# Joined row maxima turned in squares of 32 before their transfer, and small whole-array products as two column tiles

### What does this kernel compute?

```python
x = L0_attn_X
xn = _layernorm(x, axis=-1)
# _L0_attn_ref(xn): n, s = 4, 1024
Q = (X @ Wq).reshape(n, s, NUM_HEADS, KEY_WIDTH)
K = (X @ Wk).reshape(n, s, NUM_HEADS, KEY_WIDTH)
V = (X @ Wv).reshape(n, s, NUM_HEADS, VALUE_WIDTH)
raw_attn = jnp.einsum('bshe,bthe->bsth', Q, K * inv_sqrt_d)
attn = jax.nn.softmax(raw_attn, axis=2)
A = jnp.einsum('bsth,bthe->bshe', attn, V).reshape(n, s, NUM_HEADS * VALUE_WIDTH)
s = X + jax.nn.gelu(A, approximate=False) @ Wpost
# _L0_ffn_ref(xn)
g = _silu(dequantised(xn) @ dequantised(weight).T + bias)
x = x + s * g
```

### What was edited?

The maxima of a stage are joined into the first 8 columns (head, query tile) of a tile of 128 x 32. VectorE transposes it in squares of 32 x 32 into `turned`, so that each partition holds 32 consecutive queries of one head and tile. `turned` is stored row by row, and the row loads read 16 pieces of 32 numbers for each head. Three kinds of product on the whole array (the transposes of x and of the quantised tiles, and the quantised product) become two products of 64 columns each, at column positions 0 and 64; the transposes are now products with the identity.

```diff
--- before.py
+++ after.py
@@ -22,9 +22,10 @@
     QT = HALF // P
     NB = S // P
     QBK = 4
+    SQ = 32
     LN_EPS, Q_EPS, Q_MAX, QB = 1e-5, 1e-30, 7.5, 32
 
-    max_d = nc.dram_tensor("max_scratch", (2, HALF // P, P), F32, kind="Internal").ap()
+    max_d = nc.dram_tensor("max_scratch", (1, P // SQ, SQ, SQ), F32, kind="Internal").ap()
     att_d = nc.dram_tensor("att_scratch", (NP, P, S), F32, kind="Internal").ap()
     x_t = x.rearrange("b (t p) d -> p (b t) d", p=P)
     out_t = out.rearrange("b (t p) d -> p (b t) d", p=P)
@@ -93,7 +94,8 @@
         k_lo_back = [sb(f"k_lo_back{z}", [P, S]) for z in (0, 1)]
         rows_back = [sb(f"rows_back{z}", [P, HALF]) for z in (0, 1)]
         first_rows = sb("first_rows", [P, HALF], F32R)
-        maxima = sb("maxima", [P, 2, QT])
+
+        maxima, turned = sb("maxima", [P, SQ]), sb("turned", [P, SQ])
         ones_r, minus_r = sb("ones_r", [P, P], F32R), sb("minus_r", [P, P], F32R)
         vals = [sb(f"vals{z}", [P, KT, P]) for z in (0, 1)]
         probs = [sb(f"probs{k}", [P, 2, HALF]) for k in range(KT)]
@@ -159,7 +161,8 @@
         first_filled = sem("first_filled")
         extra_filled, extra_read = sem("extra_filled"), sem("extra_read")
         peaks_filled, peaks_read = sem("peaks_filled"), sem("peaks_read")
-        maxima_ready, max_stored, max_loaded = sem("maxima_ready"), sem("max_stored"), sem("max_loaded")
+        maxima_ready, maxima_turned = sem("maxima_ready"), sem("maxima_turned")
+        max_stored, max_loaded = sem("max_stored"), sem("max_loaded")
         highs_ready, lows_ready = sem("highs_ready"), sem("lows_ready")
         scores_ready, probs_ready, probs_summed = sem("scores_ready"), sem("probs_ready"), sem("probs_summed")
         pv_done, acc_read = sem("pv_done"), sem("acc_read")
@@ -167,7 +170,7 @@
         stored = [sem(f"stored{k}") for k in range(HP)]
         block = ctx.enter_context(nc.Block())
 
-        N_SET = 8
+        N_SET = 9
 
         first = {("x", 0, 0): scores[0][:, 0, :], ("q", 0, 0): acc[:, :], ("k", 0, 0): extra[:, :],
                  ("x", 0, 1): scores[0][:, 1, :], ("q", 0, 1): scores[1][:, 0, :], ("k", 0, 1): scores[1][:, 1, :]}
@@ -233,15 +236,14 @@
 
 
             def turn_maxima(s):
-                sp.wait_ge(maxima_ready, s + 1)
+                sp.wait_ge(maxima_turned, s)
                 above(sp, max_loaded, 32 * (s - 1))
-                sp.dma_start(max_d.rearrange("h t p -> p (h t)"), maxima[:, :, :].rearrange("p h t -> p (h t)"),
-                             allow_slow_non_contiguous=True).then_inc(max_stored, 16)
+                sp.dma_start(max_d.rearrange("a g c q -> (a g c) q"), turned[:, :]).then_inc(max_stored, 16)
                 sp.wait_ge(max_stored, 16 * s)
                 above(sp, scores_ready, KT * (s - 1))
                 for h in (0, 1):
-                    sp.dma_start(max_rows[s % 2][h * DH:h * DH + 1, :].bitcast(F32),
-                                 max_d[h:h + 1, :, :].rearrange("a t p -> a (t p)")).then_inc(max_loaded, 16)
+                    row = max_rows[s % 2][h * DH:h * DH + 1, :].bitcast(F32).rearrange("p (t g q) -> p t g q", t=QT, q=SQ)
+                    sp.dma_start(row, max_d[:, :, h * QT:(h + 1) * QT, :].rearrange("a g t q -> a t g q")).then_inc(max_loaded, 16)
 
             load_next_x(1)
             for s in range(NS - 1):
@@ -333,7 +335,9 @@
                 w, filled = fill(use)
                 pe.wait_ge(xn_ready, half + 1 if b == 0 else 2 * b + 2)
                 for t in range(QT):
-                    last = nc.tensor.transpose(w[:, t * P:(t + 1) * P], xn[b][:, half * QT + t, :], ident[:, :])
+                    for h in (0, 1):
+                        last = mm(w[own[h], t * P:(t + 1) * P], xn[b][:, half * QT + t, own[h]], ident[:, :],
+                                  start=True, stop=True, tile_position=col[h])
                 last.then_inc(filled, 1)
 
             def sums(use):
@@ -357,12 +361,16 @@
                     pe.wait_ge(w_quantised, 1)
                 else:
                     is_read(pe, ("quant", use[1]))
-                nc.tensor.transpose(w[:, 0:P], src, ident[:, :]).then_inc(filled, 1)
+                for h in (0, 1):
+                    last = mm(w[own[h], 0:P], src[:, own[h]], ident[:, :], start=True, stop=True, tile_position=col[h])
+                last.then_inc(filled, 1)
 
             def ffn(use):
                 w, filled = fill(use)
                 is_read(pe, ("turn_x", use[1]))
-                mm(w[:, 0:D], quant_T[:, :], ffn_wT[:, :], start=True, stop=True).then_inc(filled, 1)
+                for h in (0, 1):
+                    last = mm(w[own[h], 0:D], quant_T[:, own[h]], ffn_wT[:, :], start=True, stop=True, tile_position=col[h])
+                last.then_inc(filled, 1)
 
             def run(use):
                 kind = use[0]
@@ -686,6 +694,7 @@
             for z in (0, 1):
                 gp.memset(max_rows[z][:, :].bitcast(F32), 0.0).then_inc(consts_set, 1)
             gp.memset(maxes[:, :, :], 0.0).then_inc(consts_set, 1)
+            gp.memset(maxima[:, :], 0.0).then_inc(consts_set, 1)
             gp.memset(exponent[:, :].bitcast(mybir.dt.int32), 0x7F800000).then_inc(consts_set, 1)
             gp.memset(eps[:, :], LN_EPS).then_inc(consts_set, 1)
 
@@ -850,8 +859,13 @@
 
             def join_maxima(s):
                 dve.wait_ge(peaks_read, 8 * s + 8)
+                joined = maxes[:, :, 0:QT] if s == 0 else maxima[:, 0:2 * QT].rearrange("p (h t) -> p h t", h=2)
+                v.tensor_reduce(joined, half_maxes[:, :, :, :], AX.X, ALU.max).then_inc(maxima_ready, 1)
+
+            def turn_squares(s):
+                dve.wait_ge(maxima_ready, s + 1)
                 above(dve, max_stored, 16 * (s - 1))
-                v.tensor_reduce(maxes[:, :, 0:QT] if s == 0 else maxima[:, :, :], half_maxes[:, :, :, :], AX.X, ALU.max).then_inc(maxima_ready, 1)
+                v.transpose(turned[:, :], maxima[:, :]).then_inc(maxima_turned, 1)
 
             def spread_first_rows():
                 is_filled(dve, ("turn", 0))
@@ -928,10 +942,13 @@
                         low(("q", n + 1, 0))
                     if r == 1 and even:
                         low(("k", n + 1, 0))
+                    if r == 1 and s > 0 and s + 1 < NS:
+                        turn_squares(s + 1)
                     for at in todo[2:]:
                         reduce_peaks(*at)
                     if r == 1 and s == 0:
                         join_maxima(1)
+                        turn_squares(1)
                     if r > 1 and half == 1:
                         quantise_tile(n, 2 * r - 3)
                     for at in INVERTED_BEHIND[half][r]:
```

### What did one profiled run look like?

The page is one execution under the profiler, slowest core; times in us unless marked ns, Lnnn a source line. Parts: engine busy times, 40 slices in busy tenths (PEclk is TensorE's granted clock), DMA queues, the critical chain, the costliest instruction groups (busy, mean ns, idle before and its releaser), DMA issues.

```text
span 1585.4 us, 25652 instructions
## 1 busy us (share of the span) xinstructions
PE 1478.5 (93%) x10117; PEld 784.4 (49%) x10117; DVE 1058.2 (67%) x1345; ACT 808.5 (51%) x1123; POOL 1147.8 (72%) x548
## 2 busy tenths in 40 slices
PE   5899999999999999999999989999999999999888
PEld 2454445554444445444444544444544444455478
DVE  6577767776777777667666767666766777776433
ACT  3354565454455565544455655554545555445454
POOL 1577778777877787777678777778767778877830
PEclk9999999999999999999999999999999999999999
DMA  2000001000000001000000000000000000001352
GB/s 72 1 8 8 15 14 28 15 8 14 15 8 15 14 15 22 14 15 8 14 15 15 8 14 8 15 15 14 8 15 8 1 2 1 2 1 54 134 183 72
DMA packets 91362, 35.91 MB, mean 23 GB/s; under 512 B 67438, under 2 KB 81518, under 8 KB 91244
## 3 DMA queue, kind: packets, MB, share of 16 engines
q1 hardware_dynamic: 91244, 34.28, 8.2%
HBM read 19.33 MB, written 14.94 MB: 22 GB/s over the span
## 4 chain that ended last, share of the span: by engine, by line
PE 52%; DMA 37%; DVE 9%; SPq 1%; issue 1%; ACT 1%; POOL 0%; ACTq 0%
DMA max_scratch<-maxima 30%; PE acc L427 14%; PE scores L411 11%; DMA max_rows<-max_scratch 7%; PE extra L314 7%; DVE half_maxes L849 6%; PE peaks L395 6%; PE scores L418 5%; PE extra L327 4%; PE scores L491 4%; DVE inv_sum L866 2%; PE extra L344 1%; SPq L243 1%; DVE maxima L854 1%; PE extra L365 1%
## 5 line engine op out<-in xcount | busy, mean ns | idle before, releaser
L734 POOL TENSOR_TENSOR prob_sum<-prob_sum,probs 128x1024 f32<-128x1024 f32 x384 | 912.6, 2377 | 288.7 <-ACT probs L606 260.5
L849 DVE TENSOR_REDUCE half_maxes<-peaks 128x2 f32<-128x1024 f32 x504 | 617.9, 1226 | 409.6 <-PE peaks L395 405.3
L606 ACT ACTIVATE probs<-scores 128x1024 f32<-128x1024 f32 x512 | 500.5, 1024 | 447.7 <-PE scores L418 447.6
L427 PE MATMUL acc<-probs,vals 128*64 128x512 f32 x2048 | 492.5, 602 | 0.0
L418 PE MATMUL scores<-max_rows,minus_r 64*128 64x512 f32 x1008 | 207.8, 408 | 76.0 <-DMA max_rows<-max_scratch 75.9
L427 PEld LDWEIGHTS acc<-probs,vals 128*64 128x64 f32 x2048 | 139.5, 139 | 257.7 <-issue 215.4
L866 DVE RECIPROCAL inv_sum<-inv_sum 128x128 f32<-128x128 f32 x256 | 240.2, 941 | 2.5 <-ACT inv_sum L590 2.5
L395 PE MATMUL peaks<-k_hi,q_hi 64*128 64x512 f32 x1008 | 228.8, 450 | 3.4 <-DVE half_maxes L849 3.4
L734 POOL TENSOR_TENSOR prob_sum<-probs 128x1024 f32<-128x1024 f32 x64 | 151.3, 2363 | 75.7 <-ACT probs L606 75.2
L411 PE MATMUL scores<-q_hi,k_lo 64*128 64x512 f32 x1024 | 205.2, 396 | 0.0
L411 PE MATMUL scores<-q_hi,k_hi 64*128 64x512 f32 x1024 | 204.8, 396 | 0.0
(11 more groups left out here) (152 smaller groups left out, 927.9 us busy)
## 6 DMA issues: line engine op xcount, KB each, us to landing
att_scratch<-att SPq DMA_DIRECT2D x48, 256.0 KB, 2.1
probs<-att_scratch SPq DMA_DIRECT2D x8, 512.0 KB, 9.2
xTs<-att_scratch SPq DMA_DIRECT2D x4, 512.0 KB, 5.9
out_dram<-xn SPq DMA_DIRECT2D x8, 256.0 KB, 2.2
max_rows<-max_scratch SPq DMA_DIRECT2D x126, 2.0 KB
x_in<-in_L_attn_X SPq DMA_DIRECT2D x3, 512.0 KB, 4.0
q_hi_back<-att_scratch SPq DMA_DIRECT2D x2, 512.0 KB, 5.6
q_lo_back<-att_scratch SPq DMA_DIRECT2D x2, 512.0 KB, 6.3
```

Of the source, the lines that this page charges most:

```text
L427: last = mm(acc[own[h], :], vals[(s // 2) % 2][:, j, own[h]], probs[j][:, h, :], start=(j == 0), stop=(j == KT - 1), tile_position=col[h])
L606: sa.activation(probs[j][:, :, :], scores[j % 2][:, :, :], ACT.Exp, scale=DH ** -0.5).then_inc(probs_ready, 1)
L734: gp.tensor_tensor(prob_sum[s % 2][:, :, :], before[:, :, :], probs[j][:, :, :], ALU.add).then_inc(probs_summed, 1)
L849: v.tensor_reduce(half_maxes[:, :, f // 2, f % 2], peaks[:, :, :], AX.X, ALU.max).then_inc(peaks_read, 1)
```

### What were the times without the change?

| what | value |
|---|---|
| time, median of 3 runs | 1590.45 us (1589.44 to 1594.27) |
| the profiled execution's own time | 1587.19 us |
| its span in the profile | 1585.4 us |
| mean granted clock of TensorE | 0.977 |
| TensorE busy | 1478.5 us (93%) |
| GpSimd busy | 1147.8 us (72%) |
| VectorE busy | 1058.2 us (67%) |
| ScalarE busy | 808.5 us (51%) |
| DMA packets under 512 B | 67438 of 91362 |

### Did it help?

Faster: a run takes 7.7% less time than it did.

The changed kernel takes 1468.01 us (median of 8 runs, 1466.75 to 1469.93); the kernel before took 1589.95 us in the same comparison. The ratio is 0.9229, 95% interval 0.9207 to 0.9251: 122 us faster. The forecast was 1512 us with a range of 1504 to 1530 us. The direction was right, and the gain was half as large again as forecast.

A forecast was written before the change was run, and what follows sets the result against it. The prediction took TensorE, busy 93% of the span, to bound the attention stages. From 1590.45 us it took 75.9 of waiting and about 4 of weight loads, added 2 for new waits: 1512 us, range 1504 to 1530.

The forecast's parts named there:

- the wait for the maxima rows would vanish whole: Attention stages: TensorE's wait for max_rows, 75.9 us in 42 of 63 stages, should go, rows arriving some 7 us earlier.
- the sum: Whole kernel: 1590.45 - 75.9 - about 4 of weight loads + 2 for new waits = 1512.5 us.
- The small addition for restarts: TensorE at the 42 max_rows waits: weight loads wait too, up to 0.15 us more each, about 4 us gained.
- The 2 us for new waits on VectorE and GpSimd: VectorE and GpSimd lose the pause that let them catch up; new waits add 2 us.
- The split of the small products: Small TensorE products as two tiles of 64 columns: worth little, between 3 us gained and 3 us lost.
- The way to a slower end: Maxima store and loads: pieces cost as much as the 4-byte store, wait stays, about 1600 us; chance of slower 0.02.

### Why the forecast fell short

**The main cause of the measured outcome.** The store of the joined maxima as 1,024 separate numbers took 9 to 12 us, so that TensorE waited for the maxima rows in 42 of 63 stages, and the longer of these waits were followed by stretches of TensorE at half clock. With only the transfer changed and the small products left whole the kernel took 1470.47 us against 1592.87 us (ratio 0.9228, 0.9211 to 0.9245); the change as a whole took 1468.01 us. The traces of before and of that kernel can be compared over one piece of the program, from the first store of maxima to the last projection of values: 1405.4 us (50.6 to 1456.0) against 1295.8 us (50.8 to 1346.6), 109.6 us less. It holds

- 70.1 us of recorded waiting (75.9 us in all, without the last two waits, 3.59 and 2.15 us, which lie behind it);
- 26 us at half clock: 54.6 us at 0.50, less 2.2 us that fell into the waits themselves, halved;
- 11 us of restarts: 40 waits at 0.27 us. At the wait that ended at 825.02 us the product started 0.16 us later than the recorded idle time of 2.40 us tells, and the next started 0.34 us behind it, not 0.23 us;
- 2 to 3 us that stay unexplained.

**That the wait for the maxima rows would vanish whole** was right. The store was put at 2 to 3 us and landed in 1.4 us (median; 4.6 us at the longest); the row went from 75.9 us in 42 stages to nothing. The transpose on VectorE was put at 0.2 us and took 0.21 us.

**The step that failed is the sum.** It priced a wait by its idle time and a small addition (75.9 and 4 us) and had no term for the granted clock, although the mean clock of 0.977 stood in the table: 2.3% of 1585 us, 36 us, of which the changed kernel kept 7. Those 29 us are the largest part of the 44 us between 1512 and 1468 us; 7 us more are restarts, 2 us new waits that did not come, 2.5 us the split, and some 3 us stay open. (Runs of the kernel before differ by their clock too: the one of 1587.05 us had 0.979, the one of 1598.08 us 0.974.) That the clock follows the waits, and not the reverse, is shown by putting waits back into the changed kernel, one run each: long ones (3.2 us on average in 63 stages) brought the clock to 0.932 and the time to 1778.46 us, short ones (0.67 us in as many stages) left the clock at 0.996 and brought the time to 1522.88 us.

**The small addition for restarts** was mis-sized. It was put at about 4 us in all (weight loads that wait too, up to 0.15 us each); the timeline gives 0.27 us per wait, 11 us. The kernel with 63 short waits gives the same 0.27 us in its timeline and 0.20 us per wait in its whole time.

**The 2 us for new waits on VectorE and GpSimd** did not come. The wait for the reduction of the peaks stayed at 3.4 us. GpSimd, busy 72% of the span before and 78% after, still kept up.

**The split of the small products** was put at between 3 us gained and 3 us lost. Alone it gained 7 to 14 us (ratio 0.9933, 0.9912 to 0.9953), in a kernel whose times spread over 9 us; about 5 us of that go with a mean clock of 0.978 for 0.975. With the new transfer in place it gained 2.5 us: about 4 us in the stages (1295.8 to 1292.0 us over the piece above), less 1.5 us at the start, where the first store comes at 52.3 for 50.8 us and the clock records have one more stretch of 3.4 us at 0.50. Whether that stretch comes from the split was not tried.

**The way to a slower end**, pieces of 128 bytes that cost as much as the 4-byte store, did not occur: 128 pieces landed in 1.4 us.

### What carries over to other kernels?

A wait of TensorE costs more than the idle time that the list of waits shows: look at the granted clock in narrow windows behind the longest waits, and add (1 - clock) times the span, less what fell into the waits themselves, as a term of its own. Waits of about 3 us in every stage cost half as much again as they recorded (310 us for 200 us); the same number of waits below a microsecond cost a third more (54.9 us for 42.2 us), and none of that was the clock's. A transfer that turns a small tile by addressing single numbers can be slow out of proportion to its bytes; a 0.2 us transpose on VectorE ahead of it shortened the store from about 11 to 1.4 us, even though it then moved four times the bytes.

### What did the runs show of the hardware that was not expected?

- TensorE's granted clock fell to 0.50 for 3.4 or 6.8 us at or just behind waits of 1.84 to 3.6 us, in a kernel in which TensorE was busy 93% of the span (15 times, 58.0 us; 15 of the 23 waits of that length, none of the 19 shorter ones). With waits of 3.2 us on average in 63 stages it fell 51 times, 225 us.
- It did not fall once in 63 stages with a wait of 0.67 us each.
- A restart behind a wait cost 0.26 to 0.27 us beyond the recorded idle time at each of 27 waits of 0.2 to 2.8 us and each of 63 waits of 0.67 us, all at the full clock (0.20 us net in the whole time of the latter kernel).
- A 4 KB store of 1,024 numbers took 9.2 to 12.2 us, a 16 KB store in 128 pieces 1.4 us (median, 4.6 us at the longest). The loads were issued 6.2 to 10.6 us after the last recorded packet of the slow store, and 0.4 to 0.9 us after that of the short one.
- An fp32 product of 128 columns on the whole array, amid products in tiles of 64 columns, held up the next product for 0.42 us; as two tiles side by side, for 0.27 us.
